# Second phase of an attention and channel-mix layer: the next tile's transposing DMAs are issued behind the spreading of the reciprocals

**Trace summary.** One profiled execution on the slowest core, in us unless ns is written; L12 is line 12 of the kernel. 1 busy time (PEld: TensorE's weight loads), 2 busy tenths in 40 slices (PEclk: granted clock), 3 DMA queues, 4 the chain that ended last, 5 costly groups with the idle time before them and its releaser, 6 DMA issues.

```text
span 1647.8 us, 26090 instructions; the slowest of 8 cores (1639.7 to 1647.8 us)
## 1 busy us (share of the span) xinstructions
PE 1609.5 (98%) x7984; PEld 742.7 (45%) x7984; DVE 1075.4 (65%) x1709; ACT 808.3 (49%) x1443; POOL 235.8 (14%) x203
## 2 busy tenths in 40 slices
PE   4999998999999999999999999999999999999998
PEld 2454444444444444444444444444444444444443
DVE  5465554555538677686766867677686766867664
ACT  6586665666635643434344343453435344343440
POOL 1011111111101111110110201102111111101101
PEclk9999999999999999999999999999999999999999
DMA  8557799997653233433334243332332334233321
GB/s 252 162 175 160 156 163 176 167 184 175 146 99 76 69 92 103 94 100 84 91 93 107 87 87 100 93 94 79 92 107 77 93 105 94 96 88 91 93 81 64
DMA packets 186600, 187.29 MB, mean 114 GB/s; under 512 B 129632, under 2 KB 156256, under 8 KB 185184
## 3 DMA queue, kind: packets, MB, share of 16 engines
q1 hardware_dynamic: 165824, 133.19, 32.4%
q0 software_dynamic: 20640, 52.44, 13.9%
HBM read 113.81 MB, written 52.43 MB: 101 GB/s over the span
## 4 chain that ended last, share of the span: by engine, by line
PE 94%; DMA 2%; DVE 1%; ACT 1%; issue 1%; SPq 1%; DVEq 0%; ACTq 0%; POOLq 0%
PE B L328 14%; PE B L390 13%; PE B L376 13%; PE B L302 13%; PE B L362 13%; PE B L212 12%; PE B L227 12%; PE B L239 2%; DMA XF<-xn 1%; SPq L961 1%; PE B L336 1%; ACT sq L703 0%; PE B L349 0%; DMA xn<-xn_tm 0%; DMA x_tm<-x 0%
## 5 line engine op out<-in xcount | busy, mean ns | idle before, releaser
L915 POOL TENSOR_TENSOR xb<-xb,bo_bc 128x1024 f32<-128x1024 f32 x64 | 164.2, 2566 | 968.2 <-DMA xb<-x 928.6
L861 ACT ACTIVATE th<-B 128x512 f32<-128x512 f32 x128 | 76.1, 595 | 339.2 <-PE B L362 265.3
L376 PE MATMUL B<-WT_wvf,k_act 128*128 128x512 bf16 x1024 | 239.3, 379 | 0.0
L362 PE MATMUL B<-WT_wr,xr 128*128 128x512 bf16 x1024 | 239.3, 379 | 0.0
L328 PE MATMUL B<-xk,WT_wkf 128*128 128x512 bf16 x1024 | 227.4, 379 | 0.0
L302 PE MATMUL B<-XF,WT_wq 128*128 128x512 bf16 x1024 | 224.1, 379 | 0.0
L833 ACT ACTIVATE ae<-ae 128x512 f32<-128x512 f32 x128 | 80.1, 630 | 190.0 <-DVE ae L634 190.0
L462 DVE SCALAR_TENSOR_TENSOR kf_tm<-B,ae 128x512 bf16<-128x512 f32 x128 | 88.5, 691 | 111.7 <-ACT ae L725 110.7
L328 PEld LDWEIGHTS B<-xk,WT_wkf 128*128 128x128 bf16 x1024 | 99.0, 98 | 123.4 <-issue 6.1
L362 PEld LDWEIGHTS B<-WT_wr,xr 128*128 128x128 bf16 x1024 | 100.2, 98 | 120.8
L376 PEld LDWEIGHTS B<-WT_wvf,k_act 128*128 128x128 bf16 x1024 | 100.2, 98 | 120.8
(11 more groups left out here) (80 smaller groups left out, 1910.1 us busy)
## 6 DMA issues: line engine op xcount, KB each, us to landing
xb<-x SPq DMA_DIRECT2D x64, 512.0 KB, 3.6
y<-xb SPq DMA_DIRECT2D x63, 512.0 KB, 2.7
x_tm<-x POOLq DMA_DIRECT2D x48, 512.0 KB, 6.6
xn<-xn_tm POOLq DMA_DIRECT2D x64, 256.0 KB, 4.4
ae<-rec SPq DMA_DIRECT2D x64, 256.0 KB, 5.0
x_tm<-x SPq DMA_DIRECT2D x16, 512.0 KB, 6.0
wst<-wk SPq DMA_DIRECT2D x4, 1024.0 KB, 11.4
wst<-wv SPq DMA_DIRECT2D x4, 1024.0 KB, 22.8
```

What stands on the lines that cost most here:

```text
L362: m = pe.matmul(PS[par][:, :], xr[ti % 2][:, c, gs], WT["wr"][:, c, HS[par]], start=(c == 0), stop=(c == NCH - 1))
L376: m = pe.matmul(PS[2 + par][:, :], k_act[:, c, gs], WT["wvf"][:, c, HS[par]], start=(c == 0), stop=(c == NCH - 1))
L915: gp.tensor_tensor(xb[ga % 3], xb[ga % 3], bo_bc, ALU.add).then_inc(sem["gp_xb"], 1)
```

**Old kernel.**

| | us |
|---|---|
| median of 3 runs (1649.41 to 1871.94) | 1652.83 |
| the profiled execution's own time | 1649.29 |
| its span, slowest of 8 cores (1639.7 to 1647.8) | 1647.8 |
| TensorE (PE) busy | 1609.5 (98%) |
| VectorE (DVE) busy | 1075.4 (65%) |
| ScalarE (ACT) busy | 808.3 (49%) |
| GpSimd (POOL) busy | 235.8 (14%) |

**Computes.**

```python
def reference(x, wq, wk, wv, wo, bo, W_r, W_k, W_v, mu_r, mu_k):   # x: 16 x 4096 x 1024
    xn = layernorm(x)
    # linear attention, 16 heads
    q, k, v = heads(xn @ wq.T), heads(xn @ wk.T), heads(xn @ wv.T)
    qf, kf = elu(q) + 1, elu(k) + 1
    denom = sum(qf * sum_over_time(kf), axis=-1) + 1e-6
    attn = merge(qf @ (kf^T @ v) / denom) @ wo.T + bo
    # channel mix
    prev = shift_by_one_row(xn)
    xr = mu_r * xn + (1 - mu_r) * prev
    xk = mu_k * xn + (1 - mu_k) * prev
    ffn = sigmoid(xr @ W_r.T) * (square(relu(xk @ W_k.T)) @ W_v.T)
    return x + attn + ffn
```

**Change tried.** The issue of the next tile's eight transposing DMAs (`load_xf`), with the waits ahead of it, moves from the start of the tile's loop body on SyncE to behind the write and the four spreading reads of the reciprocals. It then stands ahead of the tile's first residual load.

```diff
         for ti in range(NTILES):
+
+            q = ti % 2
+            sp.wait_ge(sem["dv_rec"], ti + 1)
+            sp.dma_start(rec_h[q], recb).then_inc(sem["d_rw%d" % q], 16)
+            sp.wait_ge(sem["d_rw%d" % q], 16 * (ti // 2 + 1))
+            for a in range(2):
+                for hf in range(2):
+
+                    lo = 8 * a + hf
+                    sp.dma_start(rb[64 * hf:64 * hf + 64, 4 * a:4 * a + 4, :],
+                                 rec_h[q][lo:lo + 103:34, :].partition_broadcast(64)).then_inc(
+                        sem["d_rb%d" % a], 16)
             if ti + 1 < NTILES:
                 if ti > 0:
                     sp.wait_ge(sem["pe_q"], NCH * ti)
@@
                 else:
                     sp.wait_ge(sem["pe_v"], 2 * NGG)
                 load_xf(ti + 1)
-
-            q = ti % 2
-            sp.wait_ge(sem["dv_rec"], ti + 1)
-            sp.dma_start(rec_h[q], recb).then_inc(sem["d_rw%d" % q], 16)
-            sp.wait_ge(sem["d_rw%d" % q], 16 * (ti // 2 + 1))
-            for a in range(2):
-                for hf in range(2):
-
-                    lo = 8 * a + hf
-                    sp.dma_start(rb[64 * hf:64 * hf + 64, 4 * a:4 * a + 4, :],
-                                 rec_h[q][lo:lo + 103:34, :].partition_broadcast(64)).then_inc(
-                        sem["d_rb%d" % a], 16)
             for ga in range(GPT * ti, GPT * (ti + 1)):
```

More of the change, by code:

```diff
@@ L980, in sync @@
         for ti in range(NTILES):
[L981 to L987, removed]
             q = ti % 2
@@ L999, in sync @@
                         sem["d_rb%d" % a], 16)
+            if ti + 1 < NTILES:
+                if ti > 0:
+                    sp.wait_ge(sem["pe_q"], NCH * ti)
+                    sp.wait_ge(sem["dv_mk"], NCH * ti)
+                else:
+                    sp.wait_ge(sem["pe_v"], 2 * NGG)
+                load_xf(ti + 1)
             for ga in range(GPT * ti, GPT * (ti + 1)):
```

**Predicted.** The prediction took TensorE to bound the second phase; with nothing removed, waits of 0.9 to 1.9 us in each of 15 loading tiles were added, giving 1678 us, between 1655 and 1710.

**After the run.** Slower: a run takes 0.96% more time than it did.

| | before | after |
|---|---|---|
| median, all runs (us) | 1654.9 (5 runs) | 1667.01 (5 runs) |
| lowest (us) | 1649.41 | 1662.91 |
| ratio, 95% interval | | 1.0096 (1.0069 to 1.0122) |
| the profiled execution's own time (us) | 1649.29 | 1662.91 |
| its span, slowest core (us) | 1647.8 | 1661.4 |

What follows compares the result with a forecast made beforehand.

Steps and rivals of the forecast that it cites:

- TensorE bounds the second phase: Second phase: TensorE's matmuls run back to back, so every added wait lengthens the end, once for each of 15 loading tiles.
- Nothing is gained by getting the reciprocals to the queue earlier: Reciprocals on the queue: they wait for VectorE, not for the queue, so they gain nothing worth counting.
- The last transfer: Last of a tile's eight transposing transfers: issued about 9.4 us in, landing 3.1 us later; ScalarE would wait 5.4 us.
- The slack of the third attention group: TensorE's third attention group at 983.56 against the weighting's end at 980.11: 3.45 us of slack.
- the lower end: TensorE's loss per loading tile at its smallest, 0.9 us, if GpSimd's addition doesn't stretch a VectorE operation.
- The term that was too large: TensorE's loss at the weighting: 5.4 us less 3.45 slack, 0.9 to 1.9 us a tile, up to 29 us in 15.
- Overlap of the transfers with the spreading: DMA engines shared: the last transfer lands up to 4.9 us after issue, each tile loses about 3.7 us, 1708 us.
- The strongest way not to be slower: Transfers without the residual load beside them land by 980 us, the slack swallows the wait: 1651 us, no separate chance given.

**Why the prediction was right.**

The main cause of the measured 1.0096 (about 16 us) is the late landing of the transposing transfers, which VectorE's fixed order hands on to TensorE. In 13 of 16 tiles on the slowest core TensorE waits for one operation of VectorE, the weighting (L677), which frees the PSUM buffer of the tile's third attention group and stands behind two mixes of the late rows (L500, L509). These waits are 13.8 us on the mean of the eight cores. Both halves of the cause were tested. With two of the eight transfers put back to the old place the time was 1656.05 us, ratio 1.0015 (0.9988 to 1.0042); with the transfers as late as in the changed kernel, but the weighting ahead of the mixes, it was 1653.64 us, ratio 0.9998 (0.9975 to 1.002).

Point by point:

- TensorE bounds the second phase, and each wait of it adds to the end. Right: the second phase grew from 1124.07 to 1140.7 us at the median core, 16.6 us; 13.8 of it is the wait for the weighting. The rest comes mostly with the waits: about 0.16 us more per stop (a tile with a wait of 1.47 us was 1.63 us longer, 71.35 against 69.72), and on four of the eight cores one stretch at a lower clock behind such a wait.
- Nothing is gained by getting the reciprocals to the queue earlier. Right: VectorE's wait for the spread reciprocals was 129.8 us before and 121.3 after on the mean of the cores, but TensorE had stood still for them only once on three of the eight cores (1.2 to 2.1 us), which is 0.6 us on the mean.
- The last transfer was forecast to land 11.9 us after the start of the tile's first gate group (L362): issued 9.4 us behind the first one, landing 3.1 us later. Right: these two were 9.5 and 2.8 us at the median, and ScalarE's first product of the late rows, which waits for this transfer, began 11.25 to 12.7 us after the gate group in the tiles of the slowest core that lost.
- The slack of the third attention group was read as 3.45 us, from a chain of product, mixes and weighting of 3.9 us. In the changed kernel the chain takes 2.85 us (987.62 to 990.47 us) where GpSimd's addition doesn't stretch it. So TensorE waits only where the product begins more than 10.98 us after the first gate group. The forecast allowed for this: with the stretch or without it 1.9 or 0.9 us lost in a tile. The tiles that wait lose 1.08 us on the mean (110.6 us in 102 tiles of the eight cores), near the lower end.
- The term that was too large: 25 us were forecast (1678 us against 1652.83) and 16 measured. The sum took more than the lower end, and 15 tiles. Two of these, the first of each sequence, lose nothing: they have more matmuls ahead of the gates, and the product begins 8.8 us after the first gate group.
- Overlap of the transfers with the spreading was to make the last one land late, 4.9 us after its issue, with a time up to 1708 us. That didn't come: the DMA engines were fuller (96% against 76%) and the median transfer of the tile read landed later, 4.3 us against 3.1, but the last one, for which ScalarE waits, landed 2.8 us after its issue at the median, as before. With the residual load put back ahead of the transfers the time was 1699.15 us, ratio 1.0263 (1.0218 to 1.0308), near that bound; but there the transfers were also issued later, and part of the loss was a lower clock of TensorE.
- The strongest way not to be slower was that, without the residual load beside them, the transfers would land in time, by 980 us or 10.3 us after the gate group. They didn't: the last landed 12.37 us after it in the tile read. But moving that load behind them did limit the damage: 1.0096 with it behind, 1.0263 with it ahead. Moved behind the first store in the kernel before, with the transfers early, the same load cost nothing: 1652.72 us, ratio 1.0 (0.998 to 1.0021).

The Trainium skill says in "Trainium Kernel Development and Optimization", section Key Constraints, that DMAs issued from different queues run on the same 16 engines and interleave. No run here shows this of several queues, as all transfers of the second phase come from SyncE's.

**What to carry to other kernels.**

A prefetch has a due time, and it isn't the one at which its tile is computed: it is the moment from which the first engine that works in order would stand still in front of something the bottleneck needs soon. Find that due time by following the bottleneck's next buffer back to the consumer of the prefetch; here it was 10.98 us after the tile's first gate group, and up to there a wait of 6.8 us in ScalarE was free. It comes earlier where something stretches the chain behind the prefetch: a mix beside GpSimd's addition took 2.08 us more. Where a prefetch must be late, move what doesn't need it ahead of its consumer in the program: two calls moved on VectorE gave the whole loss back, with a ratio of 0.9998 to the kernel before.

**What the runs showed of the hardware.**

A short stop of TensorE can cost more than itself. In the changed kernel one core waited 3.82 us for the weighting, and between one and two microseconds after it resumed its granted clock fell to half, 1.2 in place of 2.4 GHz, for about three microseconds (stretches of the trace: length, busy times, clock, DMA share, GB/s):

```profile
632.00:634.00 2.00, 1.06 (x5) 0.51 (x6) 1.90 (x4) 0.31 (x1) 0.00 (x0) 1.00 0.00 0
634.00:637.00 3.00, 3.00 (x9) 1.09 (x8) 2.90 (x6) 1.50 (x3) 0.00 (x0) 0.54 0.00 0
...
638.00:640.00 2.00, 2.00 (x11) 0.87 (x9) 1.90 (x4) 1.60 (x3) 0.00 (x0) 1.00 0.56 225
```

That tile was 5.66 us longer than an undisturbed one (75.38 against 69.72), 1.84 more than its wait. With the residual load ahead of the transfers it came often: in 8 of the slowest core's 15 loading tiles the clock fell during such a wait or within 1.3 us after it. Its second phase was 54.0 us longer than that of the median core before, of which the waits for the weighting are 37.7. The length of the wait doesn't tell when: after one of 2.06 us the clock fell, after one of 3.18 us it didn't. The two in that trace, each with the row of the wait:

```profile
1366.03 2.64 PE L390 MATMUL B<-WT_wv,qm 128*128 128x512 bf16 x8 [2.06 <-DVE th L677]
...
1366.00:1368.00 2.00, 1.97 (x7) 0.80 (x8) 2.00 (x4) 1.30 (x4) 0.00 (x0) 0.75 0.00 0
1368.00:1371.00 3.00, 3.00 (x10) 1.13 (x9) 2.90 (x5) 0.59 (x1) 0.00 (x0) 0.60 0.04 16
...
932.03 1.89 PE L390 MATMUL B<-WT_wk,qm 128*128 128x512 bf16 x8 [3.18 <-DVE th L677]
...
928.00:932.00 4.00, 0.85 (x4) 0.20 (x3) 2.02 (x4) 2.96 (x5) 0.00 (x0) 1.00 0.04 5
932.00:936.00 4.00, 3.97 (x19) 1.88 (x20) 3.90 (x7) 1.89 (x4) 0.00 (x0) 1.00 0.00 0
```

The first two stretches follow the wait of 2.06 us (clock 0.75 and 0.60), the last two hold and follow that of 3.18 us (1.00). What decides stays open here.

Beside GpSimd's addition a VectorE mix, which reads two tiles in SBUF, took 2.83 us in place of 0.75, ending about when the addition did (632.20 against 631.65 us). That is no single case: in the kernels before, after and with two transfers ahead, all 241 mixes of the second kind (L509) that began during an addition took 2.83 to 2.88 us, and each ended about 0.55 us behind it. The weighting, which reads one of its two tiles from PSUM, began during an addition 367 times in the same traces and kept its 0.68 us. The Trainium skill, "SBUF — State Buffer", section "SBUF: two separate sides", says that VectorE and GpSimd share a pair of ports, that for a VectorE operation with two inputs in SBUF, against a GpSimd operation that reads SBUF, whichever starts first holds it for the whole instruction, and that the other blocks. The rows agree: the addition began at 629.19 us, the mix at 629.37.
